# Two graph attention layers: ScalarE instead of VectorE adds the partial softmax sums of the second layer

### What is the reference?

```python
def _L1_gnn_ref(node_matrix, adjacency_matrix, W, a):
    N, F, FP, K = (4096, 512, 64, 8)
    h = jnp.einsum('nf,kfp->knp', node_matrix, W)
    f1 = jnp.einsum('knp,kp->kn', h, a[:, :FP, 0])
    f2 = jnp.einsum('knp,kp->kn', h, a[:, FP:, 0])
    e = jax.nn.leaky_relu(f2[:, :, None] + f1[:, None, :], negative_slope=0.2)
    e = jnp.where(adjacency_matrix[None, :, :] > 0, e, -1e16)
    att = jax.nn.softmax(e, axis=-1)
    out = jnp.einsum('knm,kmp->knp', att, h)
    return jnp.transpose(out, (1, 0, 2)).reshape(N, K * FP)

# layer 0
h = jnp.maximum(_layernorm(x), 0.0)
x = x + _L0_gnn_ref(h, L0_gnn_x2, L0_gnn_v, adj)
# layer 1
h = jnp.maximum(_layernorm(x), 0.0)
x = x + _L1_gnn_ref(h, adj, L1_gnn_W, L1_gnn_a)
```

### What does the change do?

In the second layer the reduction of the two rows of four partial sums leaves VectorE. ScalarE does a copy of each 128x4 piece of `rs` onto itself, with an accumulator that writes the sum to `rsum`, two a unit, right behind the copy of the output. VectorE waits for them by a new semaphore, `summed`, and goes straight to the reciprocal.

```diff
             def add_up(u):
                 if not u.exists(-1):
                     return
                 h2 = (u.j - 1) % 2
-                v8 = (2 * u.j - 2) % 8
                 parity = ((u.j - 1) % 4) // 2
-                dve.wait_ge(s["exp"], u.at(8, 0))
-                nc.vector.tensor_reduce(rsum[:, h2, :], rs[:, v8:v8 + 2, :], AX.X, ALU.add).then_inc(s["sums"], 1)
-                dve.wait_ge(s["sums"], u.at(2, -1))
+                dve.wait_ge(s["summed"], u.at(2, 0))
                 nc.vector.reciprocal(rinv[:, h2, :], rsum[:, h2, :]).then_inc(s["sums"], 1)
-                dve.wait_ge(s["sums"], u.at(2, 0))
+                dve.wait_ge(s["sums"], u.at(1, 0))
...
+            def add_sums(u):
+
+                if not u.exists(-1):
+                    return
+                h2 = (u.j - 1) % 2
+                act.wait_ge(s["exp"], u.at(8, 0))
+                if u.exists(-3):
+                    act.wait_ge(s["added"], u.at(1, -2))
+                for sub in range(SUB):
+                    four = rs[:, (2 * u.j - 2) % 8 + sub, :]
+                    nc.scalar.activation(four, four, ACT.Copy, accum_out=rsum[:, h2, sub:sub + 1])\
+                        .then_inc(s["summed"], 1)
+
...
                     copy_out(u, b - 1)
                     if b == 5:
                         copy_o(u)
+                        add_sums(u)
                     if b % 2:
                         n = b // 2 + 1
                         exp(u, 1 + n // 4, n % 4)
```

More of the change, by code:

```diff
@@ L841, in attend1 @@
         s = {n: sem("d_" + n) for n in (
-            "masked", "exp", "leaky", "turned", "evac", "pv", "o_copied", "o_turned", "added", "sums", "filled",
+            "masked", "exp", "leaky", "turned", "evac", "pv", "o_copied", "o_turned", "added", "sums", "summed", "filled",
             "made16", "passed_dve")}
```

### What did one profiled run look like?

The page is one execution under the profiler, slowest core; times in us unless marked ns, Lnnn a source line. Parts: engine busy times, 40 slices in busy tenths (PEclk is TensorE's granted clock), DMA queues, the critical chain, the costliest instruction groups (busy, mean ns, idle before and its releaser), DMA issues. The chain is left out here.

```text
span 4882.6 us, 140298 instructions
## 1 busy us (share of the span) xinstructions
PE 4719.6 (97%) x46594; PEld 2730.8 (56%) x46594; DVE 4620.8 (95%) x5400; ACT 3709.3 (76%) x5774; POOL 1247.2 (26%) x5134
## 2 busy tenths in 40 slices
PE   6999999999999999999897999999999999999999
PEld 3444444444444444444444666666666666666666
DVE  8999999999999999999788999999999999999998
ACT  4555566666666666666536999999999999999998
POOL 2555555555555555555300000000000000000000
PEclk9999999999999999999998999999999999999999
DMA  8555552232432334323232111322123111232120
GB/s 320 184 168 168 170 149 68 68 83 65 114 70 68 83 73 105 71 67 83 77 127 112 67 69 58 136 77 77 58 76 137 63 72 58 75 138 77 58 74 27
DMA packets 257482, 474.78 MB, mean 97 GB/s; under 512 B 52064, under 2 KB 150880, under 8 KB 232848
## 3 DMA queue, kind: packets, MB, share of 16 engines
q1 hardware_dynamic: 257424, 474.07, 31.3%
HBM read 406.42 MB, written 67.57 MB: 97 GB/s over the span
## 5 line engine op out<-in xcount | busy, mean ns | idle before, releaser
L779 ACT ACTIVATE b_z<-b_z,b_nm 128x1024 f32<-128x1024 f32 x1024 | 1168.9, 1142 | 689.3 <-POOLq L576 688.4
L730 DVE CUSTOM_DVE_ANT_0 b_z<-b_s_ps,mask 128x1024 f32<-128x1024 f32 x1024 | 1206.1, 1214 | 150.3 <-PE b_s_ps L599 149.0
L1113 ACT ACTIVATE d_z<-d_z,d_mx 128x1024 f32<-128x1024 f32 x1024 | 1173.9, 1146 | 106.3 <-DVE d_mx L1063 106.3
L980 PE MATMUL d_t_ps<-ident,d_z 128*128 128x128 f32 x8192 | 1035.7, 277 | 34.0 <-ACT d_pt L1133 27.0
L1133 ACT ACTIVATE d_pt<-d_t_ps 128x1024 f32<-128x1024 f32 x1024 | 1041.4, 1017 | 32.3 <-PE d_t_ps L980 32.3
L599 PE MATMUL b_s_ps<-b_k,b_q 64*32 64x512 f32 x16384 | 1023.5, 599 | 25.0 <-DVE b_mx L730 15.0
L980 PEld LDWEIGHTS d_t_ps<-ident,d_z 128*128 128x128 f32 x8192 | 885.3, 141 | 240.4 <-issue 174.6
L996 PE MATMUL d_o_ps<-d_pt,v 128*64 128x256 f32 x8192 | 997.8, 385 | 0.2 <-ACT d_pt L1133 0.2
L742 DVE STREAM_TRANSPOSE b_z<-b_z 128x1536 f32<-128x1536 f32 x512 | 908.2, 1774 | 4.4 <-ACT b_z L779 4.4
L1045 DVE SCALAR_TENSOR_TENSOR d_z<-d_f_low,f,d_f_bc 128x3072 f32<-128x3072 f32 x256 | 874.4, 3416 | 1.9 <-DMA d_f_low<-f 1.9
L1063 DVE CUSTOM_DVE_ANT_0 d_z<-d_z,mask,d_mx 128x3072 f32<-128x3072 f32 x256 | 873.9, 3414 | 0.2 <-DVE d_z L1045 0.2
(11 more groups left out here) (88 smaller groups left out, 2924.8 us busy)
## 6 DMA issues: line engine op xcount, KB each, us to landing
mask<-masks SPq DMA_DIRECT2D x128, 1024.0 KB, 6.7
mask<-masks SPq DMA_DIRECT2D x384, 256.0 KB, 6.5
b_adj<-in_adj SPq DMA_DIRECT2D x32, 2048.0 KB, 7.9
masks<-mask SPq DMA_DIRECT2D x128, 256.0 KB, 4.0
b_q<-queries SPq DMA_DIRECT2D x256, 64.0 KB, 2.2
d_f_bc<-f SPq DMA_DIRECT2D x8, 2048.0 KB, 7.0
d_f_low<-f SPq DMA_DIRECT2D x8, 1536.0 KB, 10.8
b_k<-in_keys SPq DMA_DIRECT2D x8, 1024.0 KB, 5.2
```

The costliest lines, as they stand in the source:

```text
L730: nc.vector.tensor_tensor_reduce(out=z[:, sl, g, :], in0=s_ps[:, bank:bank + 2, :].rearrange("p b n -> p (b n)"), in1=mask[:, slot, g, :], ...
L779: nc.scalar.activation(z[:, sl, g, :], z[:, sl, g, :], ACT.Exp, bias=nm[:, sl, g:g + 1], accum_out=rs[:, sl, g:g + 1]).then_inc(s["exp"], 1)
L980: mm = pe.transpose(t_ps[:, b % 4, (2 * i + sub) * P:(2 * i + sub + 1) * P], z[:, 2 * (u.j % 2) + sub, c * P:(c + 1) * P], ident[0][:])
L1113: nc.scalar.activation(zc, zc, ACT.Exp, bias=mx[:, v8, 1:2], scale=-1.0, accum_out=rs[:, v8, e:e + 1]).then_inc(s["exp"], 1)
```

### How fast was the old version?

| what | value |
|---|---|
| time, median of three runs | 4886.14 us |
| time of the profiled execution | 4884.33 us |
| span of the profile | 4882.6 us |
| busy over the span: TensorE, VectorE, ScalarE, GpSimd | 97%, 95%, 76%, 26% |
| busy from 4000 to 4100 us: TensorE, VectorE, ScalarE | 98.7%, 99.6%, 94.7% |
| distance of one unit's reciprocal (L1076) from the next, from 4009.20, 4026.92 and 4044.65 us | 17.72 to 17.73 us |
| granted TensorE clock from 4000 to 4100 us, share of full speed | 1.00 |

### Did it help?

Change in run time: -0.52%.

The kernel with the change takes 4860.31 us, against 4885.82 us for the kernel before on the same chip, each the median of five runs: a ratio of 0.9948, 95% interval 0.9937 to 0.9959, 25.5 us faster. The span of the profile went from 4882.6 to 4856.0 us. Nearly all of it lies in the second layer. From the first copy of the output (`copy_o`) to the last it was 4878.5 - 2633.0 = 2245.5 us, and is now 4852.0 - 2631.3 = 2220.7 us: 24.8 us over 127 units, 0.195 us each.

What follows compares the result with a forecast made beforehand. The prediction took VectorE to bound the second layer: of 25.6 us saved by removing its reduction, coupling with ScalarE's loop and TensorE left 128 x 0.16 = 20 us, giving 4866 us, range 4859 to 4880 us.

Steps and rivals of the forecast that it cites:

- What bounds the layer: Second layer: VectorE sets the limit, 99.6% busy, and ScalarE's long waits, 38.6 us in 1000, are for its masking.
- What the reduction was worth: VectorE, each second-layer unit: reduction start to reciprocal start, 0.20 us, all goes; 128 units make 25.6 us.
- What a copy costs: ScalarE, second layer: each small copy with accumulator takes 0.25 us, between 0.2 and 0.3, so 0.5 us a unit.
- the copy that overlaps nothing: ScalarE, second layer: 0.40 us a copy, loop 17.84 us, 15 us slower, 4901 us; chance of slower 0.08.
- How much room ScalarE had: Second-layer loop of ScalarE and TensorE waits: 17.04 us a unit without the copies, 17.54 us with them.
- TensorE's own work: TensorE, second layer: its work alone takes 17.50 us a unit, 17.72 less its wait for ScalarE's eviction.
- no gain over 26 us: Whole kernel: gaining more than 26 us would need a faster TensorE, which nothing brings.
- The sum: Second layer: a gain of 0.16 us a unit, 20 us over 128 units, giving 4866 us.
- all three paths: Second layer, per unit: VectorE 17.52 us, ScalarE-TensorE loop with copies 17.54 us, TensorE 17.50 us, within 0.04 us.
- their coupling: Second layer: the three nearly equal paths hold each other up, leaving 0.16 us of VectorE's 0.20 us gain a unit.
- faster by over 0.2%: Whole kernel: the outcome given chance 0.70, against 0.22 for within 0.2% and 0.08 for slower.

### Why was the prediction right, and where its steps were off?

The cause of the outcome: VectorE sets the pace of the second layer, and the change takes 0.20 us a unit out of its order of work, where reduction and reciprocal started 0.20 us apart (a unit is two tiles of 128 rows for one head). 128 units make 25.6 us; 25.5 us were measured. With the reduction put back on VectorE beside ScalarE's copies, the kernel took 4881.17 us, and the kernel before the change takes 4881.17 us on that chip: nothing is left of the gain. With the reduction gone and no copies on ScalarE at all (the sums are left out), it took 0.9949 of before, against 0.9948 for the whole change, and 17.53 us a unit like it: the copies cost nothing.

**What bounds the layer.** The prediction named VectorE, from its 99.6% busy time and ScalarE's waits for it. Right, and it stays so after the change. With VectorE's reciprocal taken out of the changed kernel as well (the division is left out), another 0.20 us a unit, the kernel took 4832.81 us, 24.5 us less than the kernel without reduction and copies.

**What the reduction was worth.** The prediction took 0.20 us from start to start and not the record's 0.16 us. Right: units went from 17.72 to 17.53 us.

**What a copy costs.** The estimate was 0.25 us a copy, and the copy that overlaps nothing, 0.40 us, was the way to a slower kernel. Both were put together from the mean lengths of records. The starts were in the trace of before: an accumulator read of 0.21 us at 4016.57 us, and the eviction behind it at 4016.66 us, 0.09 us on. Measured: 0.185 us a copy with its accumulator read, since each of the two records, 0.21 to 0.22 us long, overlaps its follower by about 0.12 us. The Trainium skill says this in "Perfetto Trace Analysis", section "Optimizing Scalar/DVE Operations": ScalarE has an overhead of about 93 ns for an instruction on SBUF, and the profiled latency is about twice that, because the half that acknowledges the write overlaps with the next instruction. The trace agrees: 0.09 to 0.10 us from start to start, 0.21 to 0.22 us of record.

**How much room ScalarE had.** The prediction saw that ScalarE's total work isn't what counts, but a loop: TensorE waits for an eviction (ScalarE's copy of transposed blocks out of PSUM), ScalarE then for transposes, and between the two waits all is back to back. That loop is real. With six copies a unit instead of two it became the pace, 18.03 us, and VectorE waited 0.43 us in each. Its length was mis-sized: 17.04 us without copies in the prediction, 16.91 us in the runs. The 0.68 us of recorded wait for VectorE had been subtracted, but the exponential started 0.81 us later than it would have without a wait, as a waiting instruction also loses its overlap with the one ahead of it. With two copies the loop takes 16.91 + 0.37 = 17.28 us, 0.25 us under VectorE's 17.53 us; the prediction had 17.54 us, and half of the 0.26 us between them is the loop's length, half the price of the copies. The trace of the changed kernel bears the room out: the exponential that waits for VectorE starts 1.13 us behind an eviction (4017.37 and 4018.50 us), where one that needn't wait starts 0.90 to 0.91 us behind, so it is still 0.22 to 0.23 us late. So three copies still cost nothing (4855.44 us, 0.9945 of before), and four do (4875.10 us, 0.9987).

**TensorE's own work.** The prediction had 17.50 us, from the idle time of its matrix products, and said that no gain over 26 us was to be had without a faster TensorE. Wrong: without reduction and reciprocal a unit took 17.32 us, and the kernel 4832.81 us, 48 us under the 4881.17 us of the kernel before on that chip, with TensorE's work as it was. The starts of its transposes show a wait of 0.38 us a unit and not 0.22 us, which would have given 17.34 us; how far below 17.32 us it could go stays open.

**The sum.** Since all three paths seemed to end within 0.04 us, the prediction took off a fifth of the 25.6 us for their coupling and gave 20 us, 4866 us. No row gave the size of that loss; the longest of its three paths, 17.54 us, would alone have left 23 us. This is the step that failed: the loop, at 17.28 us, was 0.25 us a unit short of VectorE's 17.53 us, TensorE needed no more than 17.32 us, and nothing was lost. The measured 4860.31 us lies in the range of 4859 to 4880 us, near its lower end, because that end left room for VectorE's whole 25.6 us; the middle was 5.7 us too high. The forecast that it would be faster by over 0.2% held.

### What carries over to other kernels?

On the engine that sets the pace, count an instruction by the distance to the next start, with the wait between them; on an engine beside it, ask for the loop of waits that the new instructions join, not for its share of busy time. The room in such a loop is the time by which the waiting instruction's start is late, against an instruction behind the same kind of instruction where nothing waits. The recorded idle time was 0.13 us too small here; with copies priced 0.065 us too high each, it made a free move look like a marginal one. Where two engines look equally full, take a little work from one of them in a trial: the fullest row (TensorE, 99.9% by its modelled records) was not the one that held the time.

### What did the runs show of the hardware?

An activation of 128x4 with an accumulator occupies ScalarE for 0.185 us, in two instructions that each start 0.09 to 0.10 us behind the one before. It stays so over six in a row, from the first at 4001.99 to the exponential at 4003.11 us: 1.12/6 = 0.187 us each.

In the kernel without the reciprocal VectorE's records are about 0.05 us longer than in the kernel with the change (3467 against 3416 ns for the scores of 3072 columns), while the starts lie as close as before: from 4003.44 to 4006.78 us, 3.34 us, against 4002.00 to 4005.33 us, 3.33 us. VectorE's busy share reads 100% there. Groups by form, 3500 to 4500 us (busy us, mean ns, idle before), first with the change, then without the reciprocal:

```profile
L1045 DVE SCALAR_TENSOR_TENSOR d_z<-d_f_low,f,d_f_bc 128x3072 f32<-128x3072 f32 x114 | 389.5, 3416 | 0.0
L1045 DVE SCALAR_TENSOR_TENSOR d_z<-d_f_low,f,d_f_bc 128x3072 f32<-128x3072 f32 x116 | 402.2, 3467 | 0.0
```

The kernel without reduction and copies, on the same chip as the one without the reciprocal, has 3415 ns, so it isn't the chip. Why the records are longer stays open; the lengths of records aren't what the pace goes by.
